# Attention tables built without GpSimd, and a softmax whose two scans of a pair run inside the rows before either is joined

## What was changed

In the tables, GpSimd does nothing any more. TensorE adds the bias into the accumulator of xr with a bf16 product of a matrix with three rows of ones, and later takes the first part off in place with a product of minus the identity; ScalarE and VectorE read the parts out of the accumulator. VectorE forms xl + xr itself. The linear part of the score is carried for xl alone, so the side columns of xr shrink from 8 to 4 per part, and the weights need 4 products instead of 12.

In the softmax the backward scan follows the forward scan at once inside the rows; then the ends of both are scanned over the slots, each with its own buffers. A row is corrected by 16 operations that each combine an addition (or product) with the maximum (or sum), with the carried value as a scalar. The scores of a node's own edge are turned and copied ahead; the other scores are read from the accumulator in place. Reciprocal, product and the way back through TensorE go head by head. The 0/1 masks are made on ScalarE.

```diff
-XRW = HC + 2 * H
-SIDES = 2 * H
+XRW = HC + H
...
+                def without_first(t):
+                    pe.wait_ge(s["z"], t + 1)
+                    pe.wait_ge(s["first"], t + 1)
+                    nc.tensor.matmul(right[:, t % RIGHTS, :], minus[:, :], g.xr3[:, t, 0, 0:HC], start=False, stop=True,
+                                     skip_group_check=True).then_inc(s["rest"], 1)
...
-                        pe.wait_ge(s["xr"], t - 1)
-                    nc.tensor.matmul(ps[:, LEFT, t % 2, :], h_t[:, t % 2, :], g.w[0][:, 0:HC], start=True, stop=True)
-                    nc.tensor.matmul(ps[:, RIGHT, t % 2, :], h_t[:, t % 2, :], g.w[1][:, 0:HC], start=True, stop=True)
-                    for k in range(2):
-                        last = nc.tensor.matmul(ps[:, LINEAR, t % 2, k * H:(k + 1) * H], h_t[:, t % 2, :],
-                                                g.w[k][:, HC:XLW], start=True, stop=True)
-                    last.then_inc(s["proj"], 1)
+                    nc.tensor.matmul(left[:, t % 2, :], h_t[:, t % 2, :], g.w[0][:, 0:HC], start=True, stop=True)
+                    nc.tensor.matmul(lin(t), h_t[:, t % 2, :], g.w[0][:, HC:XLW], start=True, stop=True)\
+                      .then_inc(s["left"], 1)
+                    if t >= RIGHTS:
+                        pe.wait_ge(s["third"], t - RIGHTS + 1)
+                    nc.tensor.matmul(right[:, t % RIGHTS, :], h_t[:, t % 2, :], g.w[1][:, :], start=True, stop=False,
+                                     skip_group_check=True)
+                    if t == 0:
+                        pe.wait_ge(s["const"], 1)
+                    nc.tensor.matmul(right[:, t % RIGHTS, :], three[:, :], bias_parts[:, :], start=False, stop=False,
+                                     skip_group_check=True).then_inc(s["right"], 1)
+                    if t > 0:
+                        without_first(t - 1)
+                without_first(NODE_TILES - 1)
...
+                    act.wait_ge(s["rest"], t + 1)
+                    nc.scalar.copy(g.xr3[:, t, 1, 0:HC], right[:, t % RIGHTS, :]).then_inc(s["second"], 1)
...
+                    nc.scalar.copy(xl[:, t % RING, 0:HC], left[:, t % 2, :]).then_inc(s["xl"], 1)
                     if t >= LAG:
                         second_part(t - LAG)
+                    act.wait_ge(s["z"], t + 1)
+                    nc.scalar.copy(g.xr3[:, t, 0, 0:HC], right[:, t % RIGHTS, :]).then_inc(s["first"], 1)
...
-            @block.gpsimd
-            def _(pool):
-                for t in range(NODE_TILES):
-                    pool.wait_ge(s["xl"], t + 1)
-                    pool.wait_ge(s["xr"], t + 1)
-                    pool.wait_ge(s["z_used"], t + 1)
...
-                    nc.gpsimd.tensor_tensor(out=left[:, t % RING, :], in0=xr[:, t % RING, :], in1=g.xr3[:, t, 0, :],
-                                            op=ALU.subtract).then_inc(s["left"], 1)
...
+                link(nc.vector.memset(bias_parts[:, :], 0.0))
+                link(nc.vector.memset(three[:, :], 0.0))
+                link(nc.vector.tensor_copy(bias_left[:, :], g.b_sum[:, :]))
+                for k in range(PARTS):
+                    row = slice(32 * k, 32 * k + 1)
+                    link(nc.vector.tensor_copy(bias_part[:, :], bias_left[:, :]))
+                    link(nc.vector.tensor_copy(bias_parts[row, :], bias_part[row, :]))
+                    link(nc.vector.memset(three[row, :], 1.0))
+                    if k + 1 < PARTS:
+                        link(nc.vector.tensor_tensor(out=bias_left[:, :], in0=bias_left[:, :], in1=bias_part[:, :],
+                                                     op=ALU.subtract))
+                nc.vector.tensor_scalar(minus[:, :], c.ident[:, :], -1.0, None, ALU.mult).then_inc(s["const"], 1)
...
+                    nc.vector.tensor_copy(xl[:, t % RING, HC:XLW], lin(t))
+                    nc.vector.tensor_copy(linear[:, t, :], lin(t)).then_inc(s["lin"], 1)
+                    dve.wait_ge(s["xl"], t + 1)
+                    dve.wait_ge(s["right"], t + 1)
+                    if t > 0:
+                        dve.wait_ge(s["scored"], t)
+                    nc.vector.tensor_tensor(out=z[:, :], in0=right[:, t % RIGHTS, :], in1=xl[:, t % RING, 0:HC],
+                                            op=ALU.add).then_inc(s["z"], 1)
                     if t >= LAG:
-                        scores_of(t - LAG)
                         third_part(t - LAG)
+                    dve.wait_ge(s["z"], t + 1)
+                    relu_scores(nc, g, z, part[:, t, :]).then_inc(s["scored"], 1)
...
+                nc.scalar.activation(split(keep), over_heads(c.brk_before[:, :, :]), ACT.Relu, bias=1.0)\
+                  .then_inc(s["keeps"], 1)
+                for k in range(2):
+                    nc.scalar.activation(open_1[:, k, :, :], opened[k][:, :, :], ACT.Relu, bias=1.0)\
+                      .then_inc(s["keeps"], 1)
...
+                turn(ps, c.e_self)
+                pe.wait_ge(s["masked"], 1)
+                turn(er, c.e)
+                pe.wait_ge(s["es_rows"], 1)
+                for n in (0, 2):
+                    to_slots(n)
+                    to_slots(n + 1)
+                    to_rows(n)
...
-                link(nc.vector.tensor_tensor(out=c.e[:, :, 0:H], in0=c.e[:, :, 0:H], in1=c.sides[:, :, H:SIDES],
-                                             op=ALU.add))
...
+                def rows_joined(n, values, brk, brk_slot, op0, op1, start):
+                    nc.vector.tensor_tensor_scan(out=run, data0=brk, data1=values, initial=start, op0=op0, op1=op1)\
+                      .then_inc(s["scanned"], 1)
+                    dve.wait_ge(s["scanned"], n + 1)
+                    nc.vector.tensor_copy(ends[:, n, :], split(run)[:, :, :, P - 1].rearrange("r b h -> r (b h)"))\
+                      .then_inc(s["ends"], 1)
+                    dve.wait_ge(s["ends"], n + 1)
+                    dve.wait_ge(s["breaks"], 2)
+                    nc.vector.tensor_tensor_scan(out=run[:, ::-1], data0=brk_b[:, ::-1], data1=run[:, ::-1],
+                                                 initial=NEG, op0=ALU.add, op1=ALU.max).then_inc(s["scanned"], 1)
+                    dve.wait_ge(s["scanned"], n + 2)
+                    nc.vector.tensor_copy(ends[:, n + 1, :], split(run)[:, :, :, 0].rearrange("r b h -> r (b h)"))\
+                      .then_inc(s["ends"], 1)
+                    for k, step in enumerate((1, -1)):
+                        dve.wait_ge(s["slots"], n + k + 1)
+                        nc.vector.tensor_tensor_scan(out=over[:, n + k, 1:1 + SLOTS][:, ::step],
+                                                     data0=brk_slot[:, k, ::step], data1=at_slots(n + k)[:, ::step],
+                                                     initial=start, op0=op0, op1=op1).then_inc(s["over"], 1)
+                def joined(n, through, op0, op1):
+                    for k in range(2):
+                        dve.wait_ge(s["carried"], n + k + 1)
+                        link(nc.vector.tensor_copy(carry[:, n + k, :], at_rows(n + k)))
+                        if n + k > 0:
+                            dve.wait_ge(s["fixed"], (n + k) * STEPS)
+                        for b in range(SLOT_BLOCKS):
+                            for h in range(H):
+                                at = b * H + h
+                                nc.vector.scalar_tensor_tensor(
+                                    out=run[:, at * P:(at + 1) * P], in0=through[k][:, b, :],
+                                    scalar=carry[:, n + k, at:at + 1], in1=run[:, at * P:(at + 1) * P],
+                                    op0=op0, op1=op1).then_inc(s["fixed"], 1)
+                    dve.wait_ge(s["fixed"], (n + 2) * STEPS)
+                dve.wait_ge(s["breaks"], 1)
+                dve.wait_ge(s["turned"], 2)
+                rows_joined(0, er[0:SB, :], brk_f, c.slot_brk, ALU.add, ALU.max, NEG)
+                joined(0, opened, ALU.add, ALU.max)
+                dve.wait_ge(s["es_rows"], 1)
                 link(nc.vector.tensor_tensor(out=run, in0=run, in1=es, op=ALU.max))
-                nc.vector.tensor_tensor(out=er, in0=er, in1=run, op=ALU.subtract).then_inc(s["pick"], 1)
-                nc.vector.tensor_tensor(out=es, in0=es, in1=run, op=ALU.subtract).then_inc(s["pick"], 1)
-                link(nc.vector.tensor_scalar(brk_f, brk_f, 0.0, None, ALU.is_equal))
-                link(nc.vector.tensor_copy(split(more), over_heads(c.open_from_start[:, :, :])))
+                nc.vector.tensor_tensor(out=ex, in0=er[0:SB, :], in1=run, op=ALU.subtract).then_inc(s["less"], 1)
+                nc.vector.tensor_tensor(out=es, in0=es, in1=run, op=ALU.subtract).then_inc(s["less"], 1)
+                dve.wait_ge(s["less"], 2)
+                dve.wait_ge(s["keeps"], 3)
+                dve.wait_ge(s["ex"], 1)
+                rows_joined(2, ex, keep, slot_keep, ALU.mult, ALU.add, 0.0)
```

(145 more changed lines are left out.)

77 lines of the change are left out of this document (18 added, 59 removed).

## The program it belongs to

```python
xl = (x @ Wl + bl).reshape(n, H, C)
xr = (x @ Wr + br).reshape(n, H, C)
s = jax.nn.leaky_relu(xl[src] + xr[dst], NEG_SLOPE)
e = jnp.einsum('ehc,hc->eh', s, att)
m = jax.ops.segment_max(e, dst, num_segments=n)
ex = jnp.exp(e - m[dst])
denom = jax.ops.segment_sum(ex, dst, num_segments=n)
alpha = ex / denom[dst]
out = jax.ops.segment_sum(alpha[:, :, None] * xl[src], dst, num_segments=n)
return out.mean(axis=1) + b
```

## Baseline

| | before |
|---|---|
| median of the timed runs | 3423.62 us |
| the profiled execution: time, span | 3425.32 us, 3423.3 us |
| TensorE matmul, busy | 2601.5 us (76%) |
| VectorE, busy | 2372.1 us (69%) |
| ScalarE, busy | 1033.7 us (30%) |
| GpSimd, busy | 945.2 us (28%) |
| mean granted TensorE clock | 0.897 of full |

### Its profile

How to read it: one execution, slowest core, us unless ns; L and a number is a source line. 1 busy time by engine, 2 the same in 40 slices (tenths; PEclk the granted TensorE clock), 3 DMA queues, 4 the chain that set the end, 5 groups by cost and what they waited for, 6 DMA issues and landing times. The chain is left out here.

```text
span 3423.3 us, 53220 instructions
## 1 busy us (share of the span) xinstructions
PE 2601.5 (76%) x12691; PEld 1565.8 (46%) x12797; DVE 2372.1 (69%) x10977; ACT 1033.7 (30%) x2292; POOL 945.2 (28%) x958
## 2 busy tenths in 40 slices
PE   3776596267999998179956799999916995798898
PEld 1443584133555554046643355555503664344444
DVE  4666664588999999834497899999983447333323
ACT  0776693032110001135523210000012552333332
POOL 0000000056777775000004677777610000000000
PEclk8999798577999999589987799999958998899999
DMA  0000600025999997055422499999805552500000
GB/s 23 1 2 3 254 1 12 21 74 189 343 331 328 332 326 268 0 129 149 136 45 85 165 341 333 327 327 330 299 0 117 149 148 50 234 1 7 23 10 19
DMA packets 396227, 507.41 MB, mean 148 GB/s; under 512 B 29059, under 2 KB 331908, under 8 KB 394532
## 3 DMA queue, kind: packets, MB, share of 16 engines
q1 hardware_dynamic: 329380, 229.61, 23.2%
q0 software_dynamic: 66560, 274.39, 22.1%
HBM read 409.28 MB, written 94.61 MB: 147 GB/s over the span
## 5 line engine op out<-in xcount | busy, mean ns | idle before, releaser
L897 POOL DMA_INDIRECT rows<-row_table,idx x832 | 791.4, 951 | 301.6 <-DVE rows L991 171.6
L948 PE MATMUL z_ps<-xr,hot_ta 128*128 x2398 | 661.4, 382 | 71.2 <-DVE hot_ta L987 34.6
L959 PE MATMUL z_ps<-rows,ident 128*128 128x256 f32 x1664 | 567.5, 423 | 5.1 <-DMA rows<-row_table,idx 4.9
L2012 PE MATMUL dense_ps<-cnt,h 128*128 128x512 f32 (+1 forms) x1050 | 417.4, 556 | 87.2 <-ACT cnt L1970 83.5
L991 DVE SCALAR_TENSOR_TENSOR rows<-rows,att_all 128x128 f32<-128x128 f32 x1664 | 419.8, 290 | 3.5
L991 DVE SCALAR_TENSOR_TENSOR rows<-z_ps,att_all 128x128 f32<-128x128 f32 x1664 | 409.8, 284 | 0.0
L948 PEld LDWEIGHTS z_ps<-xr,hot_ta 128*128 128x128 bf16 x2496 | 241.1, 97 | 354.5 <-issue 247.3
L1286 PE MATMUL acc_m<-xr,hot_m 128*128 x1984 | 341.5, 295 | 72.8 <-DMA xr<-kept_rows 32.7
L1017 DVE TENSOR_TENSOR rows<-z_ps,rows 128x256 f32<-128x256 f32 x832 | 349.5, 420 | 9.7 <-PE z_ps L959 9.7
L1286 PEld LDWEIGHTS acc_m<-xr,hot_m 128*128 128x128 f32 x1984 | 269.2, 192 | 188.8 <-issue 185.6
L1970 DVE CAST cnt<-counts 128x512 f32<-128x512 uint16 (+1 forms) x261 | 103.1, 397 | 331.7 <-PE dense_ps L2012 308.3
(11 more groups left out here) (395 smaller groups left out, 3633.1 us busy)
## 6 DMA issues: line engine op xcount, KB each, us to landing
xr<-kept_rows SPq DMA_DIRECT2D x124, 512.0 KB, 4.1
kept_rows<-rows SPq DMA_DIRECT2D x416, 128.0 KB
spread_a<-rel_rows SPq DMA_DIRECT2D x208, 128.0 KB, 5.2
counts_line<-counts SPq DMA_DIRECT2D x1, 19550.0 KB
counts<-counts_line SPq DMA_DIRECT2D x6, 3200.0 KB, 24.5
rows<-row_table,idx POOLq DMA_INDIRECT x832, 5.8
row_table<-xl_ring SPq DMA_DIRECT2D x50, 258.0 KB, 2.0
rows<-row_table SPq DMA_DIRECT2D x32, 320.0 KB
```

The source lines that it names most:

```text
L897: nc.gpsimd.indirect_dma_start(out=rows[:, u, :], out_offset=None, in_=table, in_offset=bass.IndirectOffsetOnAxis(ap=c.idx[:, n:n + 1], ax ...
L948: nc.tensor.matmul(ps[:, n % Z, :], hot, tile[:, m, 0:HC], start=m == 0, stop=False, skip_group_check=True)
L959: nc.tensor.matmul(ps[:, n % Z, HALF_C:HC], c.ident[:, :], rows[:, n % ROWS, HALF_C:HC], start=False, stop=True, skip_group_check=True).th ...
L2012: last = nc.tensor.matmul(ps[:, SUM, q % 2, 0:size * W_NODES], h[:, k, :], cnt[:, n % BUFS, 0:size * W_NODES], start=k == 0, stop=k == NOD ...
```

## Expected

VectorE, paced by GpSimd, was taken to bound the kernel while the tables are built. Tables 33, softmax 32 and smaller parts 5 us, times two layers, make 140 us less: 3283 us predicted, range 3245 to 3330.

## Timing with the edit

The edit saved 4.9% of the run time.

The changed kernel takes 3254.94 us, median of 8 runs (3251.8 to 3256.96), against 3422.37 us for the kernel before (8 runs): a ratio of 0.9512, 95% interval 0.9501 to 0.9522. That is 167.5 us less, where 140 us were forecast. The profiled execution has a span of 3254.8 us.

The account below looks back on a forecast made before the run.

Parts of the forecast that it names:

- GpSimd sets VectorE's pace in the tables: Tables: VectorE products overlapping GpSimd's add take 1.34 us instead of 0.28, an excess of about 2.1 us per tile.
- TensorE then takes over, at 2.8 to 3.2 us per tile, 33 us less per layer: Tables: TensorE becomes the limit at 2.8 to 3.2 us per tile; about 87 us instead of 120.5 per layer.
- The fill and tail of 12 us: Tables: 12 us per layer added to the time of the 25 tiles, giving about 87 us.
- just below: Tables: ScalarE's time per tile was expected just below TensorE's 2.8 to 3.2 us.
- 32 us less per layer in the softmax: Softmax, a serial chain on VectorE: earlier copies, combined corrections, no TensorE hop between paired scans and a split reciprocal save 32 us.
- the way to the first scan: Softmax start: one 1.87 us ScalarE copy and one sum leave ahead of the first scan, 6 us with the waits.
- the first pair: Softmax, first two scans: combined products replace two passes, with no TensorE hop between scans; estimated 6 us less.
- the second pair: Softmax, second two scans: same combined products and no TensorE hop between scans; estimated 10 us less.
- the end: Softmax end: the 12.95 us reciprocal runs as four, three overlapped by the products moving alpha back; about 10 us less.
- About 5 us per layer from halved side sums and fewer weight products: Scores and weights: halved side sums and eight fewer weight products, 2.2 us of it, estimated at about 5 us per layer.
- The feared way to a slower kernel: 64 small corrections at about 1 us each and tables at half clock, above 5 us per tile: about 3450 us; slower 0.02.

## Looking back

### Why the prediction was right, and which term was too small

The kernel fell from 3422.37 to 3254.94 us, 167.5 us, inside the forecast range of 3245 to 3330 us around 3283. The main cause is the table stage, which gave 87.3 us over both layers: VectorE is no longer held up by GpSimd, which cost it 2.03 us of the 4.37 us of a tile. The softmax gave 61.8 us and the smaller parts about 11. Another 6.2 us lie in the messages stage, whose code did not change; nobody forecast them, and their cause stays open.

- **"GpSimd sets VectorE's pace in the tables": right, and shown from both sides.** Before, a 128x128 product took 0.28 us alone and 1.34 or 1.25 us under one of GpSimd's two operations, and a tile took 4.37 us. In the kernel before with those two operations moved to VectorE, no product was longer than 0.30 us, a tile took 3.55 us and the kernel 3385.38 us, 36.3 us less than the kernel before measured beside it (3421.64), with two operations of 0.6 us more on VectorE per tile. In the changed kernel with two useless GpSimd additions per tile, products of 0.82 and 1.11 us came back and the kernel took 3310.83 us, 55.9 us more. That TensorE's granted clock rose is not the cause: before, a tile took 4.36 us both from 724 to 734 us, at a clock of 0.99, and from 734 to 744 us, at 0.67. The Trainium skill's page "SBUF — State Buffer", section "Who interferes with whom", says that a VectorE instruction with two inputs in SBUF, the on-chip memory, contends with a GpSimd instruction that reads SBUF, and that one with at most one SBUF input, outside the modes that use two ports, does not. The traces agree: the products have both inputs in SBUF and went from 0.28 to 1.34 us, while the first scan of the changed softmax, which reads one input from the accumulator and starts at 1321.56 us with GpSimd at work from 1315.67 to 1325.06, took 4.42 us, as the scan behind it did with GpSimd idle.
- **Why removing GpSimd gave more than moving its work did.** VectorE could take over the two operations and gain 36.3 us, but the change lets TensorE add the bias and take the first part off in the accumulator, 0.2 us each, so that VectorE forms xl + xr in place of the bias sum and gets no more to do. Without the 2.03 us of holding up, VectorE had 2.34 us of work in a tile before; it has 2.27 now, and waits 0.21 us for TensorE. So a tile takes 2.48 us and not 3.55.
- **"TensorE then takes over, at 2.8 to 3.2 us per tile, 33 us less per layer": the mechanism right, the gain put too small.** TensorE's matmuls now follow one another without a wait, and VectorE waits for them, but a tile takes 2.48 us, and the stage shrank by 45.4 and 41.9 us. The forecast took TensorE's busy time of 78.4 us over 25 tiles, 3.1 us, scaled it to 2.4 at full clock, and put 0.4 to 0.8 us on top for two bf16 passes less one small fp32 product, without a price for either. In the trace the two passes cost 0.43 us from start to start and the small product saved 0.22 (0.36 for two, 0.14 for one), so 0.21 belonged on top: this is the step that was mis-sized, by about 0.4 us from the middle of the range. Another 0.1 us lies in the busy time: at a granted clock of 1.00 a tile's pieces made 2.29 us from start to start before, because the last piece ahead of a wait counts with its whole duration (0.31 us for a transpose, 0.11 from start to start). 2.29 and 0.21 make 2.50, against 2.48 measured. The fill and tail of 12 us came out at 12.7 and 15.2. ScalarE was not "just below" TensorE: its 43.7 us are 1.75 us per tile. Over two layers the tables gave 21.3 us more than forecast; with the 6.2 us of the messages stage this is nearly all of the 27.5 us that the forecast missed.
- **"32 us less per layer in the softmax": right in sum, 31.2 and 30.6 us.** In the first layer the way to the first scan gave 6.0 us (forecast 6), the first pair 5.2 (6), the second pair 8.9 (10) and the end 11.3 (10). With the softmax of before put back into the changed kernel it took 3312.06 us, 57.1 us more.
- **What made the softmax shorter.** The end, head by head, gives most of any one part: with it in one piece again the kernel took 3276.97 us, 22.0 us more, because TensorE's 16 products then stand behind a reciprocal of 12.95 us, and in the changed kernel only behind the first of its four parts (3.35 us) and the product with it. The order, both scans inside the rows first, gives 12.9 us: with each scan joined before the next the kernel took 3267.81 us, and waits of about 1.0 and 0.6 us on TensorE came back in each of the four rounds. The combined corrections seem to give little by themselves, 4.29 us for 16 operations against 2 x 2.29 us for two passes; they were not undone alone. About 27 us remain for them and for what else was not undone alone: the scores read from the accumulator, the earlier copies, the masks on ScalarE and dropped passes.
- **"About 5 us per layer from halved side sums and fewer weight products": right.** The scores lost 2.5 and 3.3 us, the weights 2.6 and 2.7 us.
- **The feared way to a slower kernel did not come.** A correction cost 0.27 us, not 1 us, and the tables' loop over three engines ran at a granted clock of 0.93 over the whole stage and 1.00 in its steady part, not at half.

### What to carry to other kernels

When a short VectorE operation on two SBUF operands is several times as long in some places of a timeline as in others, look at what GpSimd does at that moment before counting its offloaded work as free: here an operation given to GpSimd cost VectorE about 1 us, and doing it itself 0.6. Price a new loop by the distance from start to start of each engine's pieces in a stretch at full clock, not by busy time divided by the count, and give every piece that comes or goes a price of its own. In a serial chain, cut the long last operation into the pieces that the next engine consumes, and do all local passes before the first trip to another engine.

### What the runs showed of the hardware that was not expected

Two GpSimd operations per tile made VectorE's products 2.03 us longer in the kernel before, and two additions of the same width, placed differently, 1.37 us in the changed kernel (0.54 and 0.83), of which 1.15 reached the tile. In the second case one of them began while VectorE was already within a subtraction, which kept its 0.68 us; GpSimd's operations were also shorter there (1.04 and 1.18 us against 1.40 and 1.21), so what the placing alone makes was not separated. And the 16 corrections of 128 columns stand 0.27 us apart (4.29 us for 16), while the 128-column products of the scores stand 0.20 to 0.21 us apart in the same kernel (744.93 and 745.13 us). Each correction signals a semaphore and takes a scalar from memory for each partition; which of the two, if either, makes the difference was not tried.
